# Another schedule for the last layer norm of a retention and mixture-of-experts layer: ten uneven parts, h_hi on VectorE, GpSimd's late work reordered

### What is the reference?

```python
x = layernorm(x + retention(x))                # 4096 tokens x 256
# top 2 of 8 experts, 1024 slots for each expert
de  = dispatch(x)                              # 8 x 1024 x 256
h   = relu(einsum('ecd,ehd->ech', de, fc1_w) + fc1_b)     # hidden 1024
eo  = einsum('ech,ehd->ecd', h, fc2_w) + fc2_b
out = layernorm(x + sum over 2 of gate * eo[slot of the token])
```

### What does the change do?

The pass over all tokens is cut into ten parts of 4, 4, 4, 3, 3, 3, 3, 3, 3 and 2 tiles instead of eight of 4. Statistics begin at slot 4 instead of 5, the normalisation at slot 5 instead of 7. In the last two units ScalarE made `h_hi` by a second activation in all 16 blocks; now it does so in the six blocks 114 to 119 alone, and VectorE makes it by a copy in the other ten. GpSimd did all eight late gathers, then three roots; now roots stand between the second half of the gathers, and the late results of unit 14 are stored before the roots of unit 15.

```diff
-    STAT_SLOT = 5
-    APPLY_SLOT = 7
+    STAT_SLOT = 4
+    APPLY_SLOT = 5
+    LOADED = 6
+    PARTS = (4, 4, 4, 3, 3, 3, 3, 3, 3, 2)
+    starts = [sum(PARTS[:i]) for i in range(len(PARTS) + 1)]
...
+        def on_scalar(u, k):
+
+            return isinstance(u, int) and u == EARLY and 2 <= k < LOADED + 2
...
             def relu(e, u, k):
...
-                late = isinstance(u, int) and u >= EARLY
+                late = on_scalar(u, k)
...
-            def normalise(g):
-
-                act.wait_ge(s["fshift_done"], g + 1)
-                for a in range(GROUP):
-                    act.activation(acc_all[:, g, a, :], acc_all[:, g, a, :], ACT.Identity, bias=fshift[:, g, a:a + 1],
-                                   scale=frstd[:, g, a:a + 1]).then_inc(s["fin_done"], 1)
+            def normalise(part):
+
+                act.wait_ge(s["fshift_done"], part + 1)
+                for a in range(starts[part], starts[part + 1]):
+                    row = acc_all[:, a // GROUP, a % GROUP, :]
+                    act.activation(row, row, ACT.Identity, bias=fshift[:, a:a + 1], scale=frstd[:, a:a + 1])\
+                        .then_inc(s["fin_done"], 1)
...
-                        if 0 <= slot - APPLY_SLOT < GROUPS:
+                        if 0 <= slot - APPLY_SLOT < len(PARTS):
                             normalise(slot - APPLY_SLOT)
...
             def split(u, k):
                 g = u * HB + k
                 dve.wait_ge(s["relu_done"], g + 1)
-                if not (isinstance(u, int) and u >= EARLY):
+                if not on_scalar(u, k):
                     need(dve, s["fc2_done"], g - 2)
                     dve.tensor_copy(h_hi[:, k % 4, :], hidden[:, k % 2, :]).then_inc(s["hhi_done"], 1)
-                    dve.wait_ge(s["hhi_done"], g + 1)
+                    dve.wait_ge(s["hhi_done"], g + 1 - skipped(u, k))
...
+            def survey(part):
+
+                tiles = range(starts[part], starts[part + 1])
+                dve.wait_ge(acc_in[tiles[-1] // (2 * GROUP)], 32)
+                for a in tiles:
+                    dve.bn_stats(fstat[:, a, :], acc_all[:, a // GROUP, a % GROUP, :]).then_inc(s["fstat_done"], 1)
+                for a in tiles:
+                    hold(dve, s["fstat_done"], a + 1, s["dve_held2"])
+                    dve.bn_aggr(fmean[:, a, :], fstat[:, a, :]).then_inc(s["fmean_done"], 1)
...
-                        if slot == UE * HB - 2:
+                        if slot == UE * HB - 3:
                             dve.wait_ge(s["late_biased"], 1)
                             dve.wait_ge(scattered[0], 16 * UM * EARLY // 2)
                             dve.wait_ge(s["fc2_done"], (UNITS - 1) * HB)
-                            for half in range(2):
-                                late_total(0, half)
+                            late_total(0, 0)
+                        if slot == UE * HB - 2:
+                            late_total(0, 1)
+                            late_survey(0, 0)
                         if slot == UE * HB - 1:
-                            for half in range(2):
-                                late_survey(0, half)
+                            late_survey(0, 1)
...
-            for n in range(UE):
-                gather_late(n)
-            for g in range(3):
-                root(g)
+            gather_late(0, 0)
+            gather_late(0, 1)
+            root(0)
+            root(1)
+            gather_late(1, 0)
+            root(2)
+            gather_late(1, 1)
+            root(3)
+            root(4)
             bias_late(0)
-            for g in range(3, GROUPS):
-                root(g)
+            root(5)
+            root(6)
             bias_late(1)
-            for n in range(UE):
-                for half in range(2):
-                    late_root(n, half)
+            for part in range(7, len(PARTS)):
+                root(part)
+            late_root(0, 0, 0, UM)
             hold(pool, s["gen_saved"], 16 * GROUPS, s["pool_held2"])
             hold(pool, s["out_at_set"], 1, s["pool_held2"])
-            for n in range(UE):
-                for half in range(2):
-                    save_late(n, half)
+            for half in range(2):
+                save_late(0, half)
+            for half in range(2):
+                late_root(1, half + 1, 2 * half, 2)
+            for half in range(2):
+                save_late(1, half)
```

More of the change, by code:

```diff
@@ L836, in phase_two @@
         acc_all = sb("acc_all", [P, GROUPS, GROUP, D])
[L837 to L841, removed]
+        fstat = sb("fstat", [P, TILES, 6])
+        fmean = sb("fmean", [P, TILES, 2])
+        fvar = sb("fvar", [P, TILES])
+        frstd = sb("frstd", [P, TILES])
+        fshift = sb("fshift", [P, TILES])
         late_in, late_bias = (sb(f"late_{x}", [P, UE, UM, D]) for x in ("in", "bias"))
@@ L940, in _ @@
             act.activation(lead[:, :], lean[:, :], ACT.Tanh, scale=0.5).then_inc(s["lead_set"], 1)
-            def normalise(g):
-                act.wait_ge(s["fshift_done"], g + 1)
-                for a in range(GROUP):
-                    act.activation(acc_all[:, g, a, :], acc_all[:, g, a, :], ACT.Identity, bias=fshift[:, g, a:a + 1],
-                                   scale=frstd[:, g, a:a + 1]).then_inc(s["fin_done"], 1)
+            def normalise(part):
[4 more added lines that the diff above has]
+                        .then_inc(s["fin_done"], 1)
             def finish_late(n, half):
-                act.wait_ge(s["lshift_done"], n * 2 + half + 1)
+                act.wait_ge(s["lshift_done"], 1 if n == 0 else half + 2)
                 for m in (2 * half, 2 * half + 1):
@@ L1057, in turned, with skipped @@
                                       ALU.subtract).then_inc(s["xlo"], 1)
+            def skipped(u, k):
+                return min(max((u - EARLY) * HB + k - 2, 0), LOADED) if isinstance(u, int) else 0
             def split(u, k):
@@ L1149, in unit @@
                         slot = (q - UE) * HB + k - 2
-                        if 0 <= slot - STAT_SLOT < GROUPS:
+                        if 0 <= slot - STAT_SLOT < len(PARTS):
                             survey(slot - STAT_SLOT)
-                        if slot == UE * HB - 2:
+                        if slot == UE * HB - 3:
                             dve.wait_ge(s["late_biased"], 1)
@@ L1213, in add_rows, with gather_late @@
                                             rows_out[:, par, m, :], None, compute_op=ALU.add).then_inc(scattered[par], 16)
-            def gather_late(n):
-                for m in range(UM):
+            def gather_late(n, half):
+                for m in (2 * half, 2 * half + 1):
                     at = (EARLY + n) * UM + m
@@ L1228, in root, with late_root @@
             def root(g):
-                hold(pool, s["fmean_done"], GROUP * (g + 1), s["pool_held2"])
-                pool.tensor_scalar(fvar[:, g, :], fmean[:, g, :, 1], EPS, None, ALU.add).then_inc(s["fstep"], 1)
-                pool.tensor_scalar(fshift[:, g, :], fmean[:, g, :, 0], -1.0, None, ALU.mult).then_inc(s["fstep"], 1)
+                c = slice(starts[g], starts[g + 1])
+                hold(pool, s["fmean_done"], starts[g + 1], s["pool_held2"])
+                pool.tensor_scalar(fvar[:, c], fmean[:, c, 1], EPS, None, ALU.add).then_inc(s["fstep"], 1)
+                pool.tensor_scalar(fshift[:, c], fmean[:, c, 0], -1.0, None, ALU.mult).then_inc(s["fstep"], 1)
                 pool.wait_ge(s["fstep"], 2 * g + 1)
-                pool.tensor_tensor(frstd[:, g, :], fvar[:, g, :], minus_half[:, :], ALU.pow).then_inc(s["frstd_done"], 1)
+                pool.tensor_tensor(frstd[:, c], fvar[:, c], minus_half[:, 0:PARTS[g]], ALU.pow)\
+                    .then_inc(s["frstd_done"], 1)
                 pool.wait_ge(s["fstep"], 2 * g + 2)
                 pool.wait_ge(s["frstd_done"], g + 1)
[L1237 to L1243, removed]
+                pool.tensor_tensor(fshift[:, c], fshift[:, c], frstd[:, c], ALU.mult).then_inc(s["fshift_done"], 1)
+            def late_root(n, at, first, count):
+                c = slice(first, first + count)
+                hold(pool, s["lmean_done"], n * UM + first + count, s["pool_held2"])
                 pool.tensor_scalar(lvar[:, n, c], lmean[:, n, c, 1], EPS, None, ALU.add).then_inc(s["lstep"], 1)
@@ L1246, in late_root @@
                 pool.wait_ge(s["lstep"], 2 * at + 1)
-                pool.tensor_tensor(lrstd[:, n, c], lvar[:, n, c], minus_half[:, 0:2], ALU.pow).then_inc(s["lrstd_done"], 1)
+                pool.tensor_tensor(lrstd[:, n, c], lvar[:, n, c], minus_half[:, 0:count], ALU.pow)\
+                    .then_inc(s["lrstd_done"], 1)
                 pool.wait_ge(s["lstep"], 2 * at + 2)
```

### What does the profiler show before the change?

How to read it: one execution, slowest core, us unless ns; L and a number is a source line. 1 busy time by engine, 2 the same in 40 slices (tenths; PEclk the granted TensorE clock), 3 DMA queues, 4 the chain that set the end, 5 groups by cost and what they waited for, 6 DMA issues and landing times. The chain is left out here.

```text
span 884.6 us, 15831 instructions
## 1 busy us (share of the span) xinstructions
PE 783.6 (89%) x4738; PEld 670.0 (76%) x4738; DVE 592.6 (67%) x1470; ACT 328.7 (37%) x703; POOL 578.7 (65%) x839
## 2 busy tenths in 40 slices
PE   3999999999999999997305999999999999999970
PEld 2778788777878788786204899999999999999860
DVE  6678878787887878787223857575756666664461
ACT  3533434333433433332021434243434333434392
POOL 4536676777677676866612676776767676767676
PEclk9999999999999999999556999999999999999985
DMA  8313111111111111110014142535242524323642
GB/s 245 103 47 121 48 49 43 30 48 48 48 39 32 48 48 34 33 37 25 25 56 143 40 128 48 137 47 134 45 138 45 142 43 141 48 42 49 219 189 86
DMA packets 46930, 67.88 MB, mean 77 GB/s; under 512 B 7710, under 2 KB 38174, under 8 KB 44704
## 3 DMA queue, kind: packets, MB, share of 16 engines
q1 hardware_dynamic: 32928, 49.40, 16.4%
q0 software_dynamic: 13952, 17.88, 11.4%
HBM read 45.05 MB, written 22.23 MB: 76 GB/s over the span
## 5 line engine op out<-in xcount | busy, mean ns | idle before, releaser
L930 ACT ACTIVATE hidden<-ps_h,b_all 128x512 f32<-128x512 f32 x128 | 88.0, 687 | 182.0 <-PE ps_h L981 153.4
L979 PE MATMUL ps_out<-w_hi,h_hi 128*128 128x256 f32 x512 | 145.1, 283 | 1.2 <-DVE h_lo L1066 1.2
L981 PE MATMUL ps_out<-w_hi,h_lo 128*128 128x256 f32 x512 | 145.4, 284 | 0.0
L980 PE MATMUL ps_out<-w_lo,h_hi 128*128 128x256 f32 x512 | 145.3, 284 | 0.0
L1212 POOL DMA_INDIRECT acc_rows<-rows_out,acc_at_u x56 | 94.8, 1693 | 46.1 <-POOL rows_out L1209 39.7
L1064 DVE CAST h_hi<-hidden 128x512 fp32r<-128x512 f32 x112 | 54.7, 488 | 104.3 <-ACT hidden L930 103.8
L1066 DVE TENSOR_TENSOR h_lo<-hidden,h_hi 128x512 fp32r<-128x512 f32 x128 | 92.0, 719 | 28.1 <-ACT hidden L930 24.2
L979 PE MATMUL ps_h<-xg_hi,w_hi 128*128 128x512 f32 x256 | 104.0, 406 | 5.1 <-ACT hidden L930 4.4
L1209 POOL TENSOR_SCALAR rows_out<-rows_out,share_u 128x256 f32<-128x256 f32 x56 | 85.9, 1534 | 30.8 <-DVE rows_out L1171 30.8
L979 PEld LDWEIGHTS ps_out<-w_hi,h_hi 128*128 128x128 f32 x512 | 98.1, 192 | 7.5 <-DVE h_lo L1066 2.2
L980 PE MATMUL ps_h<-xg_lo,w_hi 128*128 128x512 f32 x256 | 102.2, 399 | 0.0
(11 more groups left out here) (181 smaller groups left out, 1905.6 us busy)
## 6 DMA issues: line engine op xcount, KB each, us to landing
landing<-in_w1T SPq DMA_DIRECT2D x8, 1024.0 KB, 4.8
landing<-in_w SPq DMA_DIRECT2D x8, 1024.0 KB, 7.6
xt_raw<-in_xT SPq DMA_DIRECT2D x32, 128.0 KB, 2.5
x_tok<-in_xk SPq DMA_DIRECT2D x32, 128.0 KB, 2.2
acc_rows<-x SPq DMA_DIRECT2D x32, 128.0 KB, 1.7
x_rows<-x SPq DMA_DIRECT2D x32, 128.0 KB, 1.8
acc_all<-acc_rows SPq DMA_DIRECT2D x8, 512.0 KB, 7.8
out<-acc_all SPq DMA_DIRECT2D x8, 512.0 KB, 2.6
```

The source lines that it names most:

```text
L930: act.activation(hidden[:, k % 2, :], ps_h[k % 2][:, :], ACT.Relu, bias=bias).then_inc(s["relu_done"], 1)
L979: pe.matmul(out_, a_hi, b_hi, start=first, stop=False, skip_group_check=True)
L980: pe.matmul(out_, a_hi, b_lo, start=False, stop=False, skip_group_check=True)
L981: return pe.matmul(out_, a_lo, b_hi, start=False, stop=last, skip_group_check=True)
```

### How fast was the old version?

| | |
|---|---|
| time, median of 3 runs (lowest, highest) | 890.09 us (888.46, 890.58) |
| the profiled execution: its time, its span | 886.42 us, 884.6 us |
| busy share of the span: PE, DVE, ACT, POOL | 89%, 67%, 37%, 65% |
| relu of one block, L930 | 687 ns mean |
| copy to h_hi on VectorE, L1064 | 488 ns mean |
| subtraction for h_lo, L1066 | 719 ns mean |

### What was expected?

The prediction took a ring of four engines in the last two units to set the end: last relu 3.5 us later plus 0.9 us of survey, 4.4 us later in all, 894.5 us, range 888 to 898.

### Faster or slower?

The edit cost 1.5% of the run time.

The changed kernel takes 902.37 us (median of 6 runs, 899.92 to 902.88) against 888.25 us before: slower, ratio 1.0148 with a 95% interval of 1.013 to 1.0166. (Before is now the median of six runs; the 890.09 us from which the forecast counted was that of three of them.) The forecast was slower too, but 894.5 us, with a range that ended at 898.

What follows compares the result with a forecast made beforehand.

Steps and rivals of the forecast that it cites:

- the first normalisation would stand ahead of the relu of block 120: Last two units, ScalarE: survey 1.8, root 2.0 and four normalisations 2.1 us after data at 832.4 us; relu 120 about 838.2 us.
- the ring of relu, split, survey (the statistics), root and normalisation: Last two units: relu 0.6, copy and subtract 1.1, survey 1.3, root 1.9, normalisation 1.6, about 6.5 to 6.9 us per two blocks.
- 3.3 to 3.5 us each: Pace of the eight blocks left from relu 120, against 3.1 us per block before; seven distances counted at 3.4 us.
- gathers and bias on GpSimd between the roots: Other GpSimd work said to stand between the roots of the ring; named beside the 3.3 to 3.5 us per block.
- 0.9 us for the survey ahead of the late sums: After the last relu: a survey of two tiles now stands ahead of the late sums and adds 0.9 us.
- GpSimd's tail: GpSimd's work at the end, which began at 862.97 us before and set the end, was to keep its length.
- The other side named in the prediction: GpSimd has slack before roots, TensorE runs at its own pace, 4.4 us return, about 886 us; chance of faster 0.17.
- in place of 3.5: Forecast delay of the last relu: start at 862.0 us against 858.5 us before, 3.5 us later.

### Why was the prediction wrong?

The forecast was 4.4 us later, and it became 14.1 us. The main cause of the measured outcome is where the statistics and the normalisation stand in the programs. With these two slots alone changed the kernel before took 899.02 us instead of 888.15; with the normalisation one slot later the changed kernel fell from 902.37 to 894.7 us, and with the slots and the parts of before to 892.3 us. The early slots put two more blocks behind the first normalisation. And they tie every pair of blocks to a ring of three engines: ScalarE's relu of a block, VectorE's split and statistics, GpSimd's root, ScalarE's normalisation and the next relu but one. With these slots alone and no copy on VectorE, the first relu behind the first normalisation started 10.7 us behind the landing of the data (the end of VectorE's wait for them), and eight blocks were left from there, 3.9 us apart; before, six were left 10.6 us behind the landing, 3.1 us apart.

The second cause is worth 3 to 4 us: two of VectorE's copies of `h_hi` waited for GpSimd's late additions. With the additions cut into halves the changed kernel took 898.46 us instead of 902.37, 3.9 us less; the interval is wide, 2.5 to 9 us, but two blocks still took 6.9 us where no copy was blocked.

- **That the first normalisation would stand ahead of the relu of block 120 and hold it to about 5.8 us behind the landing of the data (838.2 us): right.** It started 6.1 us behind it (835.61 to 841.71 us). VectorE waited 6.0 us for the data at its new slot and held `h_lo` of the block ahead of it back, as forecast.
- **That the ring of relu, split, survey (the statistics), root and normalisation would cover two blocks instead of three and set the pace: right as a mechanism.** Where no copy was blocked it took 6.9 us for two blocks, at the end of the run with GpSimd's additions cut into halves; the forecast was 6.5 to 6.9 us.
- **"3.3 to 3.5 us each" for the eight blocks left: this is the step that failed.** The seven distances from relu 120 to relu 127 were priced at 7 x 3.4 = 23.8 us and took 30.8 us (841.71 to 872.47), 4.4 each. Each link was priced as the rows of before show it on its own, and three things made links longer. Two of VectorE's copies waited for GpSimd's late additions: 2.38 instead of 0.43 us, 3.9 us in both. The statistics of the fourth part were ready at 847.6 us, and GpSimd had two gathers to issue first and began the root at 850.64 us: 3.0 us. And one of GpSimd's short operations took 0.64 instead of 0.23 us when it met VectorE's subtraction, 0.4 us in each of four roots of the chain that ended last. Together this is some 8.5 us, more than the 7.0 us by which the distances are over, so a part of it was hidden. The prediction named "gathers and bias on GpSimd between the roots", and gave them no time.
- **0.9 us for the survey ahead of the late sums: too small.** From the last relu to the first late root it was 4.5 us and became 6.6 us, 2.1 us more: ahead of it now stand the copy of the last block (0.4 us), the survey of two tiles (1.0 us), and the statistics of all four tiles of unit 14 instead of two (1 us more).
- **That GpSimd's tail, from its first late root to the end, would keep its length: right,** 21.6 and 21.8 us.

So the last relu came 10.7 us later in place of 3.5, the way from it to the late root grew by 2.1 in place of 0.9, and the tail by 0.2: 13 us, where the medians lie 14.1 us apart. The other side named in the prediction, TensorE back at its own pace, did not come: its waits for `h_lo` and for the relu rose from 5.6 to 16.0 us.

How the parts add up: VectorE's copies alone made 0.6 us less than before, within the noise, and GpSimd's new order alone 1.0 us more. But both together, with the slots and parts of before, left the kernel 4.2 us above before. With the copies alone, in GpSimd's old order, one copy met an addition and took 1.16 us; with both, two copies took 1.88 and 2.44 us, and both stand in the chain that ended last. So it is the new order together with the copies that makes copies wait, and by these rows they cost with the old slots about as much (3.5 us over a free copy) as with the new ones (3.9 us). These 4.2 us and the 10.9 us of the slots alone make 15.1 us, 1.0 us above the 14.1 us measured. The uneven parts were not tried alone.

### What carries over to other kernels?

Count, for every ring of in-order engines, how many blocks lie between a link and its next use, and multiply by the pace of the block: if the links sum to more, the ring sets the pace, whatever the busy shares say, and one slot of distance can be worth more than the work that is moved. Price each link with what else its engine has queued at that point (gathers ahead of a root) and with what another engine may run beside it (an addition on GpSimd beside a copy on VectorE), not by its time when it runs undisturbed. Two parts of a change that cost nothing alone can cost together, so try them in pairs too. An early slot is no gain when its data land later: the wait moves into the program ahead of work that was ready.

### What did the runs show of the hardware?

A copy of 128x512 from fp32 to fp32r on VectorE took 0.43 us, and 2.37 to 2.38 us when it began during an addition of GpSimd of 128x1024, ending 0.3 us behind it; with the addition in halves of 1.3 us a copy that met one took 1.29 us. The Trainium skill, SBUF — State Buffer, section "Who interferes with whom", says that a VectorE copy in a mode with two ports shares a port pair with GpSimd and that the second to start is blocked until the first is done. These rows agree; no run here shows which mode the copy was in.

VectorE's subtraction, which has two inputs in SBUF, was held as well: in the kernel with GpSimd's order and the late slots alone it took 1.55 and 1.84 us instead of 0.69 when it began during such an addition. The other direction shows too: GpSimd's operations on 128x3 and 128x4 took 0.64 instead of 0.23 us when that subtraction ran beside them. The same section of the Trainium skill says that a VectorE instruction with two inputs in SBUF contends with a GpSimd instruction that reads SBUF. The rows agree in both directions.
